# A written order for the last two units of a pipelined attention kernel, and four edits to its opening

## The chip, the cores and the metric

The kernel runs on one core of one Trainium2 chip. The time is that of one execution on the device, in microseconds (us), as the median of several runs. The core's engines are called as the profile calls them: PE (TensorE; PEld are its weight loads), DVE (VectorE), ACT (ScalarE), POOL (GpSimd) and SP (SyncE, which here issues nearly all transfers; SPq is its queue).

## The reference

Two layers over eight sequences of 512 positions and width 128. Each layer is attention with a residual, then a gated two-matrix block with a residual (the second layer rotates queries and keys by position and scales by 128 ** -0.5):

```python
x = x + attention(layernorm(x))      # 16 heads of 8, causal, softmax over 512 keys, output projection
x = x + ffn(layernorm(x))            # below
# ffn: x_prev = x moved down by one position
r = sigmoid((mu_r * x + (1 - mu_r) * x_prev) @ W_r.T)
k = square(relu((mu_k * x + (1 - mu_k) * x_prev) @ W_k.T))
out = r * (k @ W_v.T)
```

## The kernel before

One **unit** is one sequence in one layer: 16 units, `UNITS - 1` = 15 is the last. A software pipeline runs over bodies `u`. A body has four slots `s` of twelve steps `i`; every engine walks the same bodies in its own order, and semaphores tie them together. In body `u` the kernel does, for its different units at once:

- `pass1(u, s)`: scores of a group of four heads, from which DVE takes the row maxima (`row_max`). POOL splits the maxima into three bf16 terms (`split_max`), PE transposes them (`max_t`), ACT copies them to `nmax_t` (`take`), and SP writes them with four small transfers into `aug` (`put_max`, line 308).
- `pass2`: the scores once more, transposed and with the maxima taken off, through a ring of three PSUM banks. ACT applies Exp (`exps`, line 572), POOL zeroes what the mask forbids (`mask`, line 950), and PE multiplies by V (`times_v`, line 412) into the bank `pv`. Group 2 and 3 of unit `u - 1` fall into slots 0 and 1 of body `u`.
- the rest of a unit, a list of small rounds in `ROUNDS`, all through the one PSUM bank `shared`: `onat` (two transpositions of the attention output, each followed by `divide` on DVE), `attn_t`, `oproj`, `add_attn` (DVE, into `x_mid`), the second normalisation (`stats`, `mean_var` on DVE, `inv_std` and, save in the last unit, `normalise_rows` on POOL), `fx_t`, `fk` (then ReLU on ACT and `square` on POOL), `fr` (then tanh on ACT), `fv`, and `use_gate` on DVE.

The two last bodies, 16 and 17, run the same list with whatever is still active. So the feed-forward rounds of unit 14 (`fk`, `fr`, `fv`) stand there between the last products of unit 15, and unit 15's own end follows. Behind every small round of these bodies PE runs three idle matmuls (`keep_warm(3)`, line 349: an identity times itself, 128x512, nobody reads it).

The **head**: DVE takes statistics of unit 0's tiles; POOL makes `rstd`; DVE fills two constant blocks of `aug` (`memset`, line 752), then normalises unit 0 (line 789). PE projects q and k, ACT splits them into bf16 `parts` (`cast_part`, with DVE's `first_rest` between), SP writes them to DRAM as `terms` (`send_terms`, line 284, three transfers for q and three for k, of 384, 256 and 128 KB each) and reads them back in the layout of `aug` (`fetch_terms`, line 296, two transfers for each group of heads). ACT's order there is: both first casts of unit 0, `take` of unit 1's `xn_t`, both second casts of unit 0, then the q and k copies of unit 1. Until the first scores PE fills its time with 40 idle matmuls behind the waits in `pass1` (5 behind each of four, 10 and 10), and one round before them adds three.

## Time and profile before

| | us |
|---|---|
| median of three runs (718.43 to 720.82) | 718.79 |
| the profiled execution itself | 718.79 |
| its span in the trace | 717.0 |
| busy: PE, DVE, ACT, POOL | 648.1, 534.0, 500.7, 456.7 |
| mean granted clock of PE | 0.955 of full |

The span is what the trace holds; 1.79 us of the profiled execution lie around it. A busy share is a mean over the head, the 16 steady bodies and the end, which have different limits, so it doesn't say what an edit in one of them is worth.

### The profile page before, as it was taken

How to read it: one execution, taken by the hardware profiler on the slowest of the kernel's cores; microseconds unless marked ns; L12 is line 12 of the kernel's file. 1: busy time of each engine (PE TensorE's matmuls, PEld its weight loads, DVE VectorE, ACT ScalarE, POOL GpSimd, SP SyncE). 2: the span in 40 equal slices, each digit the busy share in tenths (PEclk: the TensorE clock that was granted, in tenths of full speed). 3: DMA queues.
4: the chain of work that ended last, by engine and by line, in shares of the span. 5: the costliest groups of instructions: out<-in, count | busy, mean ns of one | idle time of the engine just before them, and what ended most of it. 6: DMA issues, size and time to landing. Idle time of an engine off the chain costs nothing.

```text
span 717.0 us, 17119 instructions
## 1 busy us (share of the span) xinstructions
PE 648.1 (90%) x5545; PEld 300.3 (42%) x5545; DVE 534.0 (74%) x2443; ACT 500.7 (70%) x1074; POOL 456.7 (64%) x850
## 2 busy tenths in 40 slices
PE   7898998989899999989898998989899798989985
PEld 2323344444454444444353443434344343444343
DVE  4398787969789797959688695977869588686412
ACT  2247877887878787777776776767777577776820
POOL 7055647585747668685958769586786948645421
PEclk9959999999999999999998999989999899999999
DMA  7532414142231414333132423304332322410200
GB/s 216 155 111 57 140 34 132 47 126 56 63 99 47 133 46 134 76 113 76 47 112 76 135 68 110 85 27 134 76 114 74 96 73 65 133 48 25 79 27 15
DMA packets 52440, 62.38 MB, mean 87 GB/s; under 512 B 5120, under 2 KB 38784, under 8 KB 52224
## 3 DMA queue, kind: packets, MB, share of 16 engines
q1 hardware_dynamic: 52352, 61.30, 28.7%
q8 instruction: 44, 0.72, 0.4%
q14 instruction: 44, 0.36, 0.2%
HBM read 29.03 MB, written 27.26 MB: 79 GB/s over the span
## 4 chain that ended last, share of the span: by engine, by line
PE 51%; POOL 18%; DVE 10%; ACT 7%; issue 7%; SPq 4%; DMA 2%; POOLq 0%; ACTq 0%; DVEq 0%
PE pv L412 13%; PE p L380 9%; PE p L396 5%; DVE spill L723 5%; PE shared L492 5%; POOL xn L983 4%; PE shared L440 3%; PE shared L484 3%; SPq L308 3%; POOL qk_rot L999 3%; POOL qk_rest L995 3%; POOL probs L950 3%; PE shared L460 3%; POOL rstd L962 2%; DMA aug<-nmax_t 2%
## 5 line engine op out<-in xcount | busy, mean ns | idle before, releaser
L723 DVE CUSTOM_DVE_ANT_0 spill<-p,causal 128x128 bf16<-128x128 f32 (+3 forms) x1024 | 439.3, 486 | 123.4 <-PE p L380 121.9
L572 ACT ACTIVATE probs<-p 128x512 f32<-128x512 f32 (+2 forms) x768 | 363.5, 528 | 63.2 <-PE p L396 57.5
L380 PE MATMUL p<-aug 61*128 61x128 bf16 (+3 forms) x1024 | 226.3, 313 | 19.8 <-DVE rmax L723 19.1
L396 PE MATMUL p<-aug 64*128 64x512 bf16 (+3 forms) x1024 | 220.5, 310 | 5.4 <-DMA aug<-nmax_t 3.3
L950 POOL TENSOR_SCALAR_AFFINE_SELECT probs<-probs 128x512 f32<-128x512 f32 x256 | 163.4, 651 | 72.1 <-ACT probs L572 71.8
L412 PE MATMUL pv<-probs,v_aug 128*32 128x512 f32 (+3 forms) x2048 | 195.5, 455 | 0.0
L380 PEld LDWEIGHTS p<-aug 61*128 61x128 bf16 x1024 | 69.4, 95 | 177.7 <-DVE rmax L723 113.9
L723 DVE DVE_READ_ACCUMULATOR2_ANT rmax<- 128x1 f32 x1024 | 84.9, 83 | 0.0
L396 PEld LDWEIGHTS p<-aug 64*128 64x128 bf16 x1024 | 71.3, 95 | 28.6 <-ACT probs L572 10.9
L412 PEld LDWEIGHTS pv<-probs,v_aug 128*32 128x32 f32 x2048 | 40.9, 109 | 53.2 <-issue 35.8
L924 POOL CAST nmax_p<-rmax 128x16 bf16<-128x16 f32 x64 | 13.6, 212 | 68.1 <-DVE rmax L723 67.6
L618 ACT COPY nmax_t<-shared 12x512 bf16<-12x512 bf16 x64 | 36.5, 570 | 24.9 <-PE shared L451 23.4
L1018 POOL TENSOR_TENSOR x_sb<-gated,x_mid 128x512 f32<-128x512 f32 x15 | 19.0, 1265 | 45.8 <-DVE gated L835 45.8
L484 PE MATMUL shared<-fx,w_mix 128*128 128x512 f32 x64 | 34.2, 659 | 6.4 <-ACT fx L627 6.4
L451 PE MATMUL shared<-ident_b,nmax_p 128*12 128x128 bf16 x256 | 25.9, 227 | 12.8 <-POOL nmax_p L941 12.5
L440 PE MATMUL shared<-xn_t,w_all 128*128 128x512 f32 x64 | 36.8, 657 | 0.4 <-ACT xn_t L589 0.2
L1010 POOL TENSOR_TENSOR parts<-qk_rest,parts 128x512 bf16<-128x512 f32 x30 | 34.7, 1159 | 3.0 <-ACT parts L652 3.0
L492 PEld LDWEIGHTS shared<-w_mix,fx 128*128 128x128 f32 x256 | 29.8, 191 | 15.9 <-ACT k_relu L631 15.9
L451 PEld LDWEIGHTS shared<-ident_b,nmax_p 128*12 128x12 bf16 x256 | 17.3, 90 | 43.8 <-issue 24.5
L1008 POOL TENSOR_TENSOR qk_rest<-qk_rot,parts 128x512 f32<-128x512 f32 x30 | 34.1, 1157 | 0.9 <-ACT parts L649 0.9
L492 PE MATMUL shared<-w_mix,fx 128*128 128x128 f32 x256 | 32.8, 281 | 1.9
L649 ACT CAST parts<-qk_rot 128x512 bf16<-128x512 f32 x32 | 19.5, 613 | 19.8 <-POOL qk_rot L999 18.0
(77 smaller groups left out, 689.3 us busy)
## 6 DMA issues: line engine op xcount, KB each, us to landing
aug<-terms SPq DMA_DIRECT2D x128, 192.0 KB, 3.3
terms<-parts SPq DMA_DIRECT2D x32, 384.0 KB, 2.8
terms<-parts SPq DMA_DIRECT2D x32, 256.0 KB, 3.1
terms<-parts SPq DMA_DIRECT2D x32, 128.0 KB, 2.8
aug<-nmax_t SPq DMA_DIRECT2D x256, 3.0 KB
qk_sw<-qk SPq DMA_DIRECT2D x16, 256.0 KB, 3.7
x_sb<-in_x SPq DMA_DIRECT2D x7, 256.0 KB, 7.1
out<-x_sb SPq DMA_DIRECT2D x7, 256.0 KB, 3.2
```

The source lines that it names most:

```text
L380: last = pe.matmul(out[:, n_, :], aug[row:row + MAX_ROW, 0, pair, qt * P:(qt + 1) * P], aug[row:row + MAX_ROW, 1, pair, 0:length], start=T ...
L396: last = pe.matmul(p2[:, i % RING, m * width:(m + 1) * width], aug[row:row + HALF, 1, pair, kt * P:(kt + 1) * P], aug[row:row + HALF, 0, p ...
L412: last = pe.matmul(pv[OW * j:OW * (j + 1), kt * P:SEQ], v_operand(v, kt, g, j), probs[g % 2][:, j, P_OFF[kt]:P_OFF[kt] + SEQ - kt * P], st ...
L440: last = pe.matmul(shared[:, :], weight(v, w), xn_t[v % 2][:, :], start=True, stop=True)
L451: last = pe.transpose(shared_b[0:4 * PARTS, tile_t(t)], nmax_p[:, t, :, :, :].rearrange("p a b k -> p (a b k)"), ident_b[:, :])
L484: last = pe.matmul(shared[:, :], w_mix[:, 1, old, :], fx[:, 1 - old:1 - old + SEQ], start=(old == 0), stop=(old == 1))
L492: last = pe.matmul(shared[:, tile_t(t)], fx[:, at:at + P], w_mix[:, 0, old, :], start=(old == 0), stop=(old == 1))
L572: act.activation(dst, src, ACT.Exp).then_inc(exp_done, 1)
L618: act.copy(nmax_t[:, :], shared_b[0:4 * PARTS, 0:SEQ]).then_inc(taken[name], 1)
L723: last = dve.tensor_tensor_reduce(out=spill[:, g % 2, GH * P * (qt * (qt + 1) // 2) + j * length:GH * P * (qt * (qt + 1) // 2) + (j + 1) * ...
L950: pool.affine_select(out=blk, in_=blk, compare_op=ALU.is_ge, fill=0.0, base=0, pattern=[[0, GH], [1, P]], channel_multiplier=-1).then_inc( ...
L1010: pool.tensor_tensor(parts[:, 2, side, :], qk_rest[:, half], parts[:, 1, side, :], ALU.subtract).then_inc(part2, 1)
```

## The change

The edits are five.

1. After body 15 each engine runs a `finish()` that writes its order out. On PE, unit 15's products come as early as they can, then `onat`, `attn_t` and `oproj` of unit 15, and only then `fk`, `fr` and `fv` of unit 14. The list `TAIL` gives these rounds three PSUM banks (bank 0 is `shared`, 1 and 2 are of the ring `p1`, which is free by then), and `room()` says which; unit 15 has an `x_last` in place of `x_mid`. Idle matmuls stand at four places, 2, 2, 4 and 2 of them, in place of three behind each of nine rounds.
2. For groups 2 and 3 of unit 15 ACT issues two of the four transfers of the maxima, right behind its own copy, and SP the other two (`late`).
3. For unit 0 ACT issues the three transfers of k's terms, and SP those of q.
4. DVE fills the constant blocks of `aug` after it has normalised unit 0.
5. Of the 40 idle matmuls ahead of the first scores 22 stay (3 behind each of four waits, 6, 4).

```diff
+TAIL = [
+    (UNITS - 1, "max_t", 3, 0),
+    (UNITS - 2, "attn_t", 0, 0),
+    (UNITS - 2, "oproj", 0, 0),
+    (UNITS - 2, "fx_t", 0, 0),
+    (UNITS - 1, "onat", 0, 0),
+    (UNITS - 1, "onat", 1, 1),
+    (UNITS - 1, "attn_t", 0, 2),
+    (UNITS - 1, "oproj", 0, 0),
+    (UNITS - 2, "fk", 0, 1),
...
+    (UNITS - 1, "fv", 0, 2),
+]
...
+        def late(v, g):
+
+            return v == UNITS - 1 and g >= 2
...
                 for at, (side, t0, n, part, step) in enumerate(TERM_RUNS):
+                    if v == 0 and side:
+                        break
...
                 for par in range(2):
                     row = HALF * par + MAX_ROW
+                    if par and late(v, g):
+                        break
...
                     for side in range(2):
                         pe.wait_ge(part1, side + 1)
-                        keep_warm(5)
+                        keep_warm(3)
                         pe.wait_ge(part2, side + 1)
-                        keep_warm(5)
+                        keep_warm(3)
                     pe.wait_ge(operands_set, 4)
-                    keep_warm(10)
+                    keep_warm(6)
                     pe.wait_ge(terms_out, 16 * len(TERM_RUNS))
-                    keep_warm(10)
+                    keep_warm(4)
...
+                    if late(v, k):
+                        act.wait_ge(taken[name], v * 4 + (k + 1))
+                        for jj in range(2):
+                            act.dma_start(aug[HALF + MAX_ROW:2 * HALF, 0, 2 * k + jj, :],
+                                          nmax_t[6 + 3 * jj:6 + 3 * jj + PARTS, :]).then_inc(max_in[k], 16)
...
+                if v == 0 and k and side:
+                    act.wait_ge(part0, 2)
+                    act.wait_ge(part1, 2)
+                    act.wait_ge(part2, 2)
+                    for of, t0, n, part, step in TERM_RUNS[PARTS:]:
...
+                        act.dma_start(terms_d[0, of, t0:t0 + n].rearrange("t p n -> p t n"), src).then_inc(terms_out, 16)
...
-                if v == 0 and which == 0:
-                    for par in range(2):
-
-                        ones = slice(HALF * par + HALF // 2, HALF * (par + 1))
-                        dve.memset(aug[ones, 1, :, :].rearrange("p a n -> p (a n)").bitcast(F32), TWO_MINUS_ONES).then_inc(operands_set, 1)
...
                     normalise(v, 0, x_at(v), t)
+                if v == 0 and t == TILES - 1:
+                    for par in range(2):
+
+                        ones = slice(HALF * par + HALF // 2, HALF * (par + 1))
+                        dve.memset(aug[ones, 1, :, :].rearrange("p a n -> p (a n)").bitcast(F32), TWO_MINUS_ONES).then_inc(operands_set, 1)
```

PE's order from the last `pass2` of unit 15 on, before. `shared<-ident,xn` is `fx_t`, `shared<-fx,w_mix` is `fk`, `shared<-w_mix,fx` is `fr`, `shared<-w_v,k_sq` is `fv` (all of unit 14 here), `pv` is `times_v` of unit 15, `shared<-ident,o_t` is `onat`:

```order
L477 MATMUL shared<-ident,xn 128x128 x4
L396 MATMUL p<-aug 128x128 x4
L484 MATMUL shared<-fx,w_mix 128x512 x2
L412 MATMUL pv<-probs,v_aug 32x512 x4
L492 MATMUL shared<-w_mix,fx 128x128 x8
L349 MATMUL p<-ident_b 128x512 x3
L412 MATMUL pv<-probs,v_aug 32x384 x4
L412 MATMUL pv<-probs,v_aug 32x256 x4
L499 MATMUL shared<-w_v,k_sq 128x128 x4
L349 MATMUL p<-ident_b 128x512 x3
L412 MATMUL pv<-probs,v_aug 32x128 x4
```

The same place of the change, where `p` stands for the banks 1 and 2:

```order
L432 MATMUL p<-aug 128x128 x4
L448 MATMUL pv<-probs,v_aug 32x512 x4
L514 MATMUL shared<-ident,xn 128x128 x4
L448 MATMUL pv<-probs,v_aug 32x384 x4
L448 MATMUL pv<-probs,v_aug 32x256 x4
L448 MATMUL pv<-probs,v_aug 32x128 x4
L496 MATMUL shared<-ident,o_t 128x128 x4
L496 MATMUL p<-ident,o_t 128x128 x4
L385 MATMUL p<-ident_b 128x512 x2
L502 MATMUL p<-ident,attn 128x128 x4
L385 MATMUL p<-ident_b 128x512 x2
L508 MATMUL shared<-w_all,attn_t 128x128 x4
```

`fk`, `fr` and `fv` of unit 14 and their idle matmuls are gone from between the products. The rows that follow there are `fk`, `fr`, `fv` of unit 14, four idle matmuls, then `fx_t`, two idle matmuls, `fk`, `fr` and `fv` of unit 15.

POOL's end before: the four masks of group 3 of unit 15, `square` of unit 14 (`k_sq`), `add_ffn` of unit 14 (`x_sb`), the three operations of `inv_std` of unit 15, and its `square`:

```order
L950 AFFINE_SELECT probs<-probs 128x4x128 x4
L1025 TENSOR_TENSOR k_sq<-k_relu 128x512
L1018 TENSOR_TENSOR x_sb<-gated,x_mid 128x512
L959 TENSOR_TENSOR ve<-mv,eps_t 128x4
L960 TENSOR_TENSOR nmean<-zero_t,mv 128x4
L962 TENSOR_TENSOR rstd<-ve,mhalf 128x4
L1025 TENSOR_TENSOR k_sq<-k_relu 128x512
```

and in the change:

```order
L1122 AFFINE_SELECT probs<-probs 128x4x128 x4
L1197 TENSOR_TENSOR k_sq<-k_relu 128x512
L1131 TENSOR_TENSOR ve<-mv,eps_t 128x4
L1132 TENSOR_TENSOR nmean<-zero_t,mv 128x4
L1134 TENSOR_TENSOR rstd<-ve,mhalf 128x4
L1190 TENSOR_TENSOR x_sb<-gated,x_mid 128x512
L1197 TENSOR_TENSOR k_sq<-k_relu 128x512
```

`square` of unit 14 stays ahead of `inv_std` of unit 15, but the `fk` that it needs now stands behind unit 15's `oproj` on PE; `add_ffn` went behind `inv_std`.

ACT in the head before, from the first casts of unit 0 on (`qk_rot` rows of line 602 are unit 1's q and k):

```order
L649 CAST parts<-qk_rot 128x512 x2
L589 COPY xn_t<-shared 128x512
L652 CAST parts<-qk_rest 128x512 x2
L602 ACTIVATE qk_rot<-shared 128x512 x2
L611 COPY v_aug<-shared 128x32x8 x2
L649 CAST parts<-qk_rot 128x512
```

and in the change:

```order
L747 CAST parts<-qk_rot 128x512 x2
L682 COPY xn_t<-shared 128x512
L750 CAST parts<-qk_rest 128x512 x2
L758 DMA terms<-parts 128x3x512
L758 DMA terms<-parts 128x2x512
L758 DMA terms<-parts 128x512
L695 ACTIVATE qk_rot<-shared 128x512 x2
L704 COPY v_aug<-shared 128x32x8 x2
L747 CAST parts<-qk_rot 128x512
```

Three transfers now stand between unit 0's second casts and unit 1's q and k.

## Rows read from the trace of the kernel before

**Rows 1.** Chain of work that ended last, in the head: start us, us, what.

```profile
23.40 9.28 PE p L349 x43
```

**Rows 2.** Head, timeline: start, duration, engine, line, out<-in; in brackets idle time and releaser.

```profile
5.33 1.02 POOL L962 TENSOR_TENSOR rstd<-ve,mhalf 128x4 f32<-128x4 f32 x1
...
7.57 1.76 DVE L752 MEMSET aug<- 32x2048 f32 x1 [0.48 <-issue]
...
10.66 0.63 PE L433 MATMUL shared<-ident,xn 128*128 128x128 f32 x4 [2.25 <-DVE xn L789]
...
15.22 1.73 POOL L983 TENSOR_SCALAR xn<-x_sb,nmean,rstd 128x128 f32<-128x128 f32 x4 [0.22 <-POOL rstd L962]
...
17.75 0.58 ACT L589 COPY xn_t<-shared 128x512 f32<-128x512 f32 x1
...
18.23 1.14 ACT L652 CAST parts<-qk_rest 128x512 bf16<-128x512 f32 x2
...
18.89 1.29 DVE L807 TENSOR_TENSOR parts<-qk_rest,parts 128x512 bf16<-128x512 f32 x2 [0.27 <-ACT parts L652]
```

**Rows 3.** Head, SP's queue: how long issuing one transfer takes.

```profile
22.25 0.81 SPq L284 DMA_DIRECT2D terms<-parts  x1
...
26.30 0.43 SPq L296 DMA_DIRECT2D aug<-terms  x1
```

**Rows 4.** Transfers: the one issued at 26.30, its size, us from issue to landing.

```profile
aug<-terms SPq DMA_DIRECT2D x1, 192.0 KB, 4.5
```

**Rows 5.** Busy us (instructions) by stretch: PE, PEld, DVE, ACT, POOL; then granted clock.

```profile
669.00:692.00 23.00, 21.71 (x182) 9.69 (x182) 3.92 (x16) 14.21 (x31) 11.07 (x23) 1.00 0.25 70
```

**Rows 6.** Chain, from unit 14's `fk` to the copy of `pv`.

```profile
683.16 1.96 PE shared L484 x4
...
686.11 1.98 PE shared L492 x16
...
689.96 1.09 PE shared L499 x8
...
691.69 0.40 PE pv L412 x8
...
692.17 0.59 ACT o_t L580
```

**Rows 7.** Chain, the end of unit 15.

```profile
693.96 0.44 DVE attn L776
...
697.49 1.14 PE shared L471 x8
...
701.23 0.98 POOL rstd L962
...
705.16 3.06 PE shared L484 x4
...
708.96 2.06 PE shared L492 x16
...
711.85 1.14 PE shared L499 x8
...
713.12 0.70 DVE gated L835
```

**Rows 8.** PE's timeline: `fx_t` of unit 15.

```profile
703.43 0.66 PE L477 MATMUL shared<-ident,xn 128*128 128x128 f32 x4 [4.17 <-DVE xn L789]
```

**Rows 9.** One stretch of the head: PE's busy us, clock, DMA share, GB/s.

```profile
22.00:23.00 1.00, 0.88 (x7) 1.00 1.10 383
```

**Rows 10.** SP's queue, the last transfer of unit 15's last maxima.

```profile
674.75 0.64 SPq L308 DMA_DIRECT2D aug<-nmax_t  x1
```

**Rows 11.** Waits of ACT from 664 to 683: us in total, times, longest.

```profile
ACT probs L572 <- PE p L396: 2.0, 8, 0.4
```

**Rows 12.** POOL's timeline: masks of group 3, and `square` of unit 15.

```profile
681.56 1.23 POOL L950 TENSOR_SCALAR_AFFINE_SELECT probs<-probs 128x512 f32<-128x512 f32 x2
...
709.05 1.04 POOL L1025 TENSOR_TENSOR k_sq<-k_relu 128x512 f32<-128x512 f32 x1 [6.84 <-ACT k_relu L631]
```

More of the change, by code:

```diff
@@ L439, in shared_round @@
                         pe.wait_ge(before[0], due(pe, before[1]))
-                    last = pe.matmul(shared[:, :], weight(v, w), xn_t[v % 2][:, :], start=True, stop=True)
+                    last = pe.matmul(out, weight(v, w), xn_t[v % 2][:, :], start=True, stop=True)
                 elif name == "vproj":
@@ L444, in shared_round @@
                     for t in range(TILES):
-                        last = pe.matmul(shared[:, tile_t(t)], xn_t[v % 2][:, tile_t(t)], weight(v, 2), start=True, stop=True)
+                        last = pe.matmul(out[:, tile_t(t)], xn_t[v % 2][:, tile_t(t)], weight(v, 2), start=True, stop=True)
                 elif name == "max_t":
@@ L459, in shared_round @@
                         for bank in range(BANKS):
-                            last = pe.transpose(shared[:, tile_t(2 * n + bank)], o_t[:, bank, tile_t(2 * k + n)], ident[:, :])
+                            last = pe.transpose(out[:, tile_t(2 * n + bank)], o_t[:, bank, tile_t(2 * k + n)], ident[:, :])
                 elif name == "attn_t":
+                    pe.wait_ge(taken["onat"], (v + 1) * NAT)
                     if before:
@@ L470, in shared_round @@
                     for t in range(TILES):
-                        last = pe.matmul(shared[:, tile_t(t)], attn_t[:, tile_t(t)], weight(v, 3), start=True, stop=True)
+                        last = pe.matmul(out[:, tile_t(t)], attn_t[:, tile_t(t)], weight(v, 3), start=True, stop=True)
                 elif name == "fx_t":
@@ L596, in take @@
                         act.wait_ge(made[name], due(act, v + 1))
-                        act.copy(qk[:, half], shared[:, :]).then_inc(taken[name], 1)
+                        act.copy(qk[:, half], src).then_inc(taken[name], 1)
                     else:
@@ L621, in take @@
                     act.wait_ge(made[name], due(act, v + 1))
-                    act.copy(attn_t[:, :], shared[:, :]).then_inc(taken[name], 1)
+                    act.copy(attn_t[:, :], src).then_inc(taken[name], 1)
                 elif name == "fx_t":
@@ L695, in body, with finish @@
                                 take(u + 2, "kproj", 0)
+            def finish():
+                exps(UNITS - 1, 2, 0)
+                exps(UNITS - 1, 2, 1)
+                exps(UNITS - 1, 2, 2)
+                exps(UNITS - 1, 2, 3)
+                exps(UNITS - 1, 2, 4)
+                take(UNITS - 1, "max_t", 3)
+                exps(UNITS - 1, 2, 5)
+                exps(UNITS - 1, 2, 6)
+                exps(UNITS - 1, 2, 7)
+                take(UNITS - 2, "attn_t", 0)
+                exps(UNITS - 1, 2, 8)
+                exps(UNITS - 1, 2, 9)
+                exps(UNITS - 1, 2, 10)
+                out_copy(UNITS - 1, 1)
+                exps(UNITS - 1, 2, 11)
+                exps(UNITS - 1, 3, 0)
+                exps(UNITS - 1, 3, 1)
+                exps(UNITS - 1, 3, 2)
+                exps(UNITS - 1, 3, 3)
+                exps(UNITS - 1, 3, 4)
+                exps(UNITS - 1, 3, 5)
+                exps(UNITS - 1, 3, 6)
+                exps(UNITS - 1, 3, 7)
+                exps(UNITS - 1, 3, 8)
+                exps(UNITS - 1, 3, 9)
+                exps(UNITS - 1, 3, 10)
+                exps(UNITS - 1, 3, 11)
+                take(UNITS - 2, "fx_t", 0)
+                out_copy(UNITS - 1, 3)
+                take(UNITS - 1, "attn_t", 0)
+                take(UNITS - 2, "fk", 0)
+                take(UNITS - 2, "fr", 0)
+                take(UNITS - 1, "fx_t", 0)
+                take(UNITS - 1, "fk", 0)
+                take(UNITS - 1, "fr", 0)
             run(act, body)
+            finish()
         @block.vector
@@ L1095, in body, with finish @@
                                 mask(u, 1, 1)
+            def finish():
+                split_max(UNITS - 1, 3)
+                mask(UNITS - 1, 1, 2)
+                mask(UNITS - 1, 1, 3)
+                mask(UNITS - 1, 2, 0)
+                mask(UNITS - 1, 2, 1)
+                mask(UNITS - 1, 2, 2)
+                mask(UNITS - 1, 2, 3)
+                inv_std(UNITS - 2, 1)
+                normalise_rows(UNITS - 2, 1, 0)
+                normalise_rows(UNITS - 2, 1, 1)
+                normalise_rows(UNITS - 2, 1, 2)
+                normalise_rows(UNITS - 2, 1, 3)
+                mask(UNITS - 1, 3, 0)
+                mask(UNITS - 1, 3, 1)
+                mask(UNITS - 1, 3, 2)
+                mask(UNITS - 1, 3, 3)
+                square(UNITS - 2)
+                inv_std(UNITS - 1, 1)
+                normalise_rows(UNITS - 1, 1, 0)
+                normalise_rows(UNITS - 1, 1, 1)
+                normalise_rows(UNITS - 1, 1, 2)
+                normalise_rows(UNITS - 1, 1, 3)
+                add_ffn(UNITS - 2)
+                square(UNITS - 1)
+                add_ffn(UNITS - 1)
             run(pool, body)
+            finish()
 def kernel(**inputs):
```

180 lines of the change are left out of this document (137 added, 43 removed).

## Prediction

> **What bounds the kernel now.** I read the chain that ended last first, at both ends of the span, since the change touches only those; then the timelines of the engines beside it.
>
> In the head the chain lies on PE: 43 idle matmuls in a row from 23.40, and the first scores at 32.68 [rows 1], 0.216 us each. They are no work, so the question is what would hold PE without them. Three things stand ahead of them. DVE's second constant block runs 7.57 to 9.33, though `rstd` of unit 0 is there at 6.35; PE idles 2.25 us for the normalised tiles and starts at 10.66 [rows 2]. POOL normalises unit 1 only from 15.22 to 16.95, behind its own constant blocks, and ACT's copy of unit 1's transposed tiles at 17.75 stands in ACT's order ahead of the second casts at 18.23; DVE's last subtractions then end at 20.18 [rows 2]. And the first transfer pair back into `aug`, which the first scores need, has its second half issued at 26.30 [rows 3], landing 4.5 us later, at 30.8 [rows 4]. So 1.9 us of the idle matmuls are pure delay, and the rest covers the transfer.
>
> In the 23 us from 669 to 692 PE is busy 21.71, ACT 14.21 [rows 5]: PE bounds, and 1.96 + 1.98 + 1.09 us of its work are unit 14's `fk`, `fr` and `fv`, which stand ahead of the last product; that ends at 692.09 [rows 6]. From there on everything is one thread: `divide` ends the first time at 694.40, `oproj` at 698.63, `rstd` at 702.21, `fx_t` follows at 703.43 after PE idled 4.17 us, `fk` takes 3.06, `fr` and `fv` end at 712.99 [rows 7, 8]. Here PE has nothing to do for long, while unit 14's work could have waited for this.
>
> **The change, part by part.** *Products of unit 15 first.* Between 683.16 and 692.09 stand unit 14's three rounds, 5.03 us [rows 6], and two triples of idle matmuls, 6 x 0.216 = 1.3 us [rows 1]. 6.3 of the 8.9 us leave. What stays are the products, 2.6 us, and they need POOL's masks of group 3. POOL takes two from 681.56, 0.62 each [rows 12]; the other two wait today for exponentials that stand behind ACT's `fx` copy. That copy now comes last, so four masks in a row end at 684.0. PE can start at 682.2 with the first: 2.6 us of products and 0.67 of `fx_t` of unit 14 end at 685.5, 6.6 earlier than 692.09. **-6.6.**
>
> *ACT issues two of four maxima transfers for groups 2 and 3.* The trace shows no issue on ACT. SP's of the same form takes 0.64 [rows 10]. Two with their gap hold ACT 1.35 us each time, between `max_t` and the exponentials of steps 5 to 7. Behind group 2's, the ring of three banks and ACT's waits for PE, 2.0 us in eight pieces [rows 11], take it up. Behind group 3's, the exponentials that are held are followed by unit 14's `attn_t` copy, and so by its `oproj`, its second normalisation on POOL and then the masks of group 3. All of this is in-order, so I pass the 1.35 on nearly whole: **+1.3**. What it buys is a landing 1.3 us earlier, when PE waits for the landing a few tenths at most. Bounds: 0, if ACT's slack takes it up, and 2.6, if SP and ACT slow each other to twice the time; I take the value of the row.
>
> *`onat` in two banks.* From ACT's copy of `pv` at 692.17 [rows 6] to the end of the first `divide` it is 2.23 us, and the second transposition with its `divide` adds 1.6 [rows 7]. Now the second transposition runs while DVE divides, so the second adds 0.85, DVE's own part (twice 0.4). **-0.75.**
>
> *Unit 14's rounds behind unit 15's `oproj`.* PE has them done in 1.96 + 2.0 + 1.14 = 5.1 us. But POOL's order keeps unit 14's `square` ahead of unit 15's `inv_std`. Today `rstd` ends 3.58 us after `oproj` [rows 7]. Now: `fk` 1.96, ReLU 0.6 [an ACT copy of rows 6], `square` 1.04 [rows 12], handovers 0.3, and then the three small operations, whose last takes 0.98 [rows 7], together 1.33: 5.25 us after `oproj`. **+1.65.** `fr` and `fv` of unit 14 and four idle matmuls are over some 0.4 us before unit 15's tiles are normalised, so they delay nothing, by little.
>
> *`fx_t` and `fk` of unit 15.* Today the clock falls in the 4.17 us without work [rows 8]: `fk` takes 3.06 where unit 14's took 1.96 [rows 6, 7], and three slow idle matmuls stand ahead of it. From the end of the normalisation at 703.39 to the end of `fk` it is 4.83 us. With the gap filled: 0.67 for `fx_t`, 0.59 for ACT's copy, 0.25 of handovers, 1.96: 3.5. **-1.35.**
>
> *`fr` and `fv` in banks of their own.* Today `fr` waits for the ReLU to leave the bank and `fv` for the tanh: 4.77 us from the end of `fk` to 712.99 [rows 7]. Now `fr` goes beside ReLU and `square` (0.6 + 1.04 + handovers, under its 2.06), then `fv` 1.14: 3.25. **-1.5.** The rest, `gated` at 713.12 to the end of the span, 3.9 us, stays.
>
> The end: -6.6 + 1.3 - 0.75 + 1.65 - 1.35 - 1.5 = **-7.25**.
>
> *Head.* Moving DVE's blocks lets PE take unit 0's tiles 2.25 us earlier, but the second casts still wait for unit 1's copy at 17.75 in ACT's order, which POOL sets [rows 2]; nothing of it arrives. DVE's blocks now stand ahead of unit 1's statistics: they end about 13.45, when POOL is free for them at 13.7, a cover of 0.2 us; without it the lack passes to 15.22. **0.**
>
> ACT issuing k's terms: in the second from 22 to 23 the DMA engines move 383 GB/s, at full share [rows 9], on the transfers that SP issued alone. Earlier issue only lengthens their queue: **0** for the landing. The Trainium skill, DMA: Bandwidth & Descriptors, "Issuing engines are not separate DMA queues", says that transfers from several engines share sixteen DMA engines and that only issue time is saved; the trace agrees with its 383 GB/s on one queue, and by the rule the part could bring at most the issue time of three transfers, under 2 us, where by the row it brings none. On ACT it costs: three issues of 0.43 to 0.81 [rows 3], say 1.9 us from 20.2 on, ahead of unit 1's q copy, which today starts at 19.70. Then copy, k projection, copy, v projection (0.6 + 1.1 + 0.6 + 1.14, handovers 0.3) bring PE to 25.85 instead of 23.40. Behind it 3 + 22 idle matmuls take 5.4: 31.2, against 32.68. The landing at 30.8 is just covered. **-1.5.** Bounds: -1.9, where the landing itself decides, and 0 (below).
>
> Sum: -8.75 on the span of 717.0: 708.25. The profiled execution took 718.79, 1.79 more than its span, and equals the median, so I say **710.0**.
>
> **The rivals.**
> *The clock falls in the head.* With the tiles earlier, PE is through unit 0's projections near 13.5 (my estimate, 2.25 us less than now and some idle matmuls faster) and has nothing until POOL's tiles at 16.95 [rows 2], 3.5 us. At the end of the kernel 4.17 idle us were followed by a `fk` of 3.06 [rows 7, 8]. If the level of 1.2 GHz lasts into the idle matmuls, up to half of the 25 take twice their time, +1.5 to +2.7: the head's gain is gone, **711.7**. For it speaks the row, against it that 7 us with work lie between. The Trainium skill, TensorE: Matmul & The Clock Gate, "What's actually happening", has it that an idle array goes back to half rate and that work releases it; by it this rival is possible and would show as long idle-matmul rows before 31.
> *ACT's issues cost the path nothing*, the exponentials catch up within ACT's 2.0 us of waits [rows 11]: 717.0 - 10.1 + 1.8 = **708.7**.
> *Unit 14's end holds unit 15's.* The cover of 0.4 us fails, or unit 1's 0.2 us in the head; each tenth goes to the end. With 1 us: **711.0**.
> *Slower.* An issue on ACT could cost far more than on SP. Five of them bear on the path (three in the head, two behind the last maxima). The gain without them is 717.0 to about 706; at 0.64 us they cost 3. To lose all it takes 2.3 us and more for each; from about 2.7 each on: **722**. Nothing in SP's rows is above 0.81 here.
> *It doesn't do what it says:* the products don't close up, since masks or exponentials hold them as long as `fk` did. Then 4 us less: **714**.
>
> **How the numbers follow.** My forecast 0.58, clock in the head 0.17, free issues 0.13, unit 14 holds 0.05, no closing up 0.04, slower 0.03. The first four span 708.7 to 711.7; with the bounds of ACT's issues (another +1.3 or, in the head, -0.4) I take **707.6 to 713.0**. A run tells 0.3% (2.2 us) from no change: faster 0.95, same 0.02, slower 0.03.
>
> **What would show it.** In the changed trace: ACT's copy of `pv` (the second of its kind for unit 15) at 685 to 686 in the span's time less the head's gain; unit 14's `square` directly ahead of unit 15's three small POOL operations; `fk` of unit 15 at 1.96 us with a full clock; `fr` without a wait behind it; first scores at 31.2; casts of unit 0 still at 18.23; three issues on ACT of 0.4 to 0.8. I am wrong if PE's products still wait at 683 to 690, if the two issues of the last group hold ACT for much more or less than 1.35 us, or if the 636 us between change their pace at all, since no order in them is touched.

## The result, and the profile after

| | before | changed |
|---|---|---|
| median, us | 719.46 | 714.52 |
| lowest to highest, runs | 718.43 to 720.82, 8 | 711.87 to 716.18, 8 |
| span of the profiled execution | 717.0 | 712.9 |
| mean granted clock of PE | 0.955 | 0.958 |

The ratio is 0.9925, with a 95% interval of 0.9911 to 0.9939: 5.4 us faster, where the forecast was 8.8 with a range that ended at 713.0. The direction was right; the time lies outside the range. One execution of k2 below took 834.25 us, a slow one: it counts in k2's median and not in its ratio.

The chain of work that ended last in the changed kernel, from the copy of `pv` on, answers to [rows 6, 7]:

```profile
690.73 0.59 ACT o_t L672
...
695.11 1.16 PE shared L508 x8
...
698.83 1.04 POOL k_sq L1197
...
700.19 0.97 POOL rstd L1134
...
703.79 2.00 PE p L521 x4
...
707.71 1.17 PE p L536 x8
709.01 0.70 DVE gated L980
```

L508 is `oproj` of unit 15, L521 its `fk`, L536 its `fv`. `k_sq` (unit 14's `square`) stands ahead of `rstd`, as the order showed. `fk` takes 2.00 us in place of 3.06. From the copy of `pv` to `gated` it is 18.28 us, before 20.95. But the copy itself is at 690.73, only 1.44 us earlier than the 692.17 of [rows 6]; the forecast wanted it at 685 to 686.

Why it is late stands on the timeline of the same kernel, ACT's and PE's rows around the last two sets of maxima (start, duration; in brackets the idle time ahead and what ended it). ACTq is ACT issuing transfers:

```profile
665.89 2.19 ACTq L715 DMA_DIRECT2D aug<-nmax_t  x2
...
668.12 2.23 ACT L664 ACTIVATE probs<-p 128x384 f32<-128x384 f32 x5 [2.27 <-issue]
668.67 0.39 PE L432 MATMUL p<-aug 64*128 64x256 bf16 x2 [1.47 <-ACT probs L664]
...
671.49 1.77 PE L448 MATMUL pv<-probs,v_aug 128*32 128x512 f32 x8
...
675.55 1.49 ACTq L715 DMA_DIRECT2D aug<-nmax_t  x2
677.09 1.26 ACT L664 ACTIVATE probs<-p 128x384 f32<-128x384 f32 x3 [1.57 <-issue]
677.63 0.39 PE L432 MATMUL p<-aug 64*128 64x256 bf16 x2 [1.71 <-ACT probs L664]
...
679.43 1.77 PE L508 MATMUL shared<-w_all,attn_t 128*128 128x128 f32 x8
...
681.88 1.69 PE L448 MATMUL pv<-probs,v_aug 128*32 128x512 f32 x8
```

The exponentials stand still for 2.27 and 1.57 us while ACT issues, PE idles 1.47 and 1.71 us for them, and rows on PE that take 1.07 (`pv`) and 1.16 (`oproj`) elsewhere take 1.7 to 1.8 after it. From the copy to `nmax_t` of group 2 to that of group 3 it is 9.68 us, before 7.49: the stall behind group 2 costs 2.2 us. The single issues, in the chain of work of the same stretch:

```profile
665.89 1.48 ACTq L715
667.40 0.67 ACTq L715
...
675.55 0.68 ACTq L715
676.26 0.78 ACTq L715
```

And the clock, by stretches of two us (length; busy us and instructions of PE, PEld, DVE, ACT, POOL; granted clock; DMA share, GB/s):

```profile
667.00:669.00 2.00, 0.53 (x4) 0.20 (x3) 1.79 (x6) 0.88 (x3) 0.00 (x0) 1.00 0.02 6
...
671.00:673.00 2.00, 2.00 (x10) 0.26 (x9) 0.79 (x4) 1.26 (x3) 0.85 (x5) 0.51 0.00 0
...
681.00:683.00 2.00, 2.00 (x13) 0.43 (x12) 1.62 (x6) 1.40 (x4) 0.64 (x1) 0.50 0.99 286
```

In the first PE has 0.53 us of work; in the two others it is busy throughout, at the lower of its two levels.

The head, timeline of the changed kernel, answers to [rows 1, 2]:

```profile
13.70 1.29 DVE L949 TENSOR_TENSOR qk_rest<-qk_rot,parts 128x512 f32<-128x512 f32 x2 [0.41 <-ACT parts L747]
13.80 0.66 POOL L1132 TENSOR_TENSOR nmean<-zero_t,mv 128x4 f32<-128x4 f32 x1
14.41 1.46 POOL L1134 TENSOR_TENSOR rstd<-ve,mhalf 128x4 f32<-128x4 f32 x1
16.09 1.75 POOL L1155 TENSOR_SCALAR xn<-x_sb,nmean,rstd 128x128 f32<-128x128 f32 x4 [0.22 <-POOL rstd L1134]
17.89 1.12 PE L469 MATMUL shared<-ident,xn 128*128 128x128 f32 x4 [4.79 <-POOL xn L1155]
...
19.09 0.59 ACT L682 COPY xn_t<-shared 128x512 f32<-128x512 f32 x1 [4.91 <-PE shared L469]
...
21.64 2.27 ACTq L758 DMA_DIRECT2D terms<-parts  x3
...
24.03 0.60 ACT L695 ACTIVATE qk_rot<-shared 128x512 f32<-128x512 f32 x1 [3.31 <-issue]
24.68 2.07 PE L476 MATMUL shared<-xn_t,w_all 128*128 128x512 f32 x2 [2.46 <-ACT qk_rot L695]
...
34.23 0.50 PE L416 MATMUL p<-aug 61*128 61x128 bf16 x6
```

Beside DVE's subtraction POOL's `nmean` for unit 1 takes 0.66 us and its `rstd` 1.46, where they took 0.20 and 1.01 before, so unit 1's tiles come 0.87 us later than the 15.22 of [rows 2]. PE idles 4.79 us for them, and its first row after that is slow. ACT's three issues (0.40, 0.56, 1.25 us by the chain) hold unit 1's q copy until 24.03; its k projection takes 2.07 where 1.1 is full clock. First scores: 34.23, where the forecast had 31.2 and before was 32.61. The bodies gave 1.0 of these 1.6 us back: `nmax_t` of group 2 is at 665.28, before at 664.63.

### The profile page after: what moved, and what is told of

It is laid out like the page before. It is cut to its first block, busy times and chain, and to the rows that moved or that the text cites. A ratio compares the mean times of both kernels' runs of the same rounds, so it can differ in the third digit from the quotient of the medians.

```text
span 712.9 us, 17058 instructions
## 1 busy us (share of the span) xinstructions
PE 636.9 (89%) x5507; PEld 297.4 (42%) x5507; DVE 534.0 (75%) x2443; ACT 500.4 (70%) x1074; POOL 458.8 (64%) x850
## 4 chain that ended last, share of the span: by engine, by line
PE 45%; POOL 23%; DVE 9%; ACT 8%; issue 7%; SPq 4%; DMA 2%; ACTq 1%; POOLq 0%; DVEq 0%
PE pv L448 12%; PE p L416 9%; DVE spill L867 5%; POOL xn L1155 5%; PE p L432 5%; PE shared L529 4%; POOL probs L1122 4%; POOL rstd L1134 3%; PE shared L476 3%; SPq L340 3%; ACT probs L664 3%; POOL qk_rot L1171 3%; POOL qk_rest L1167 3%; PE shared L496 2%; DMA aug<-nmax_t 2%
## 5 line engine op out<-in xcount | busy, mean ns | idle before, releaser
L529 PEld LDWEIGHTS shared<-w_mix,fx 128*128 128x128 f32 x240 | 28.0, 191 | 15.0 <-ACT k_relu L729 14.5
L1134 POOL TENSOR_TENSOR rstd<-ve,mhalf 128x4 f32<-128x4 f32 x32 | 33.1, 1034 | 0.0
L521 PE MATMUL shared<-fx,w_mix 128*128 128x512 f32 x56 | 28.1, 625 | 5.4 <-ACT fx L725 5.3
L529 PE MATMUL shared<-w_mix,fx 128*128 128x128 f32 x240 | 30.7, 281 | 1.8
```

The lines of the kernel that those rows point to most:

```text
L529: last = pe.matmul(out[:, tile_t(t)], fx[:, at:at + P], w_mix[:, 0, old, :], start=(old == 0), stop=(old == 1))
L1134: pool.tensor_tensor(rstd[which][:, :], ve[which][:, :], mhalf[:, :], ALU.pow).then_inc(ln_rstd[which], 1)
```

## The experiments

Two intervals of each profile carry most of it: the start of the first scores, and the time from ACT's `nmax_t` of unit 15 (group 2 or 3) to the copy of its last `pv`. Ratios are to the kernel before on the same chip, with 95% intervals.

| kernel | median | ratio | first scores | g2 to `pv` | g3 to `pv` |
|---|---|---|---|---|---|
| before | 719.46 | | 32.61 | 27.54 | 20.05 |
| changed | 714.52 | 0.9925 (0.9911 to 0.9939) | 34.23 | 25.45 | 15.77 |
| k1: SP issues all maxima | 710.13 | 0.9864 (0.9840 to 0.9887) | 32.39 | 20.84 | 13.35 |
| k2: SP issues k's terms | 712.46 | 0.9891 (0.9865 to 0.9916) | 30.36 | 24.93 | 15.05 |
| k3: constant blocks first again | 712.77 | 0.9904 (0.9881 to 0.9927) | 33.14 | 24.82 | 15.03 |
| k4: the order of the end alone | 709.99 | 0.9860 (0.9838 to 0.9883) | 33.98 | 20.82 | 13.33 |
| k5: idle matmuls in the head's gap | 715.86 | 0.9948 (0.9930 to 0.9967) | 33.91 | 24.84 | 15.05 |
| k6: before, with ACT issuing maxima | 723.12 | 1.0050 (1.0031 to 1.0070) | 32.68 | 31.42 | 21.74 |
| k7: SP issues everything | 707.08 | 0.9835 (0.9812 to 0.9858) | 30.32 | 20.86 | 13.36 |
| k8: ACT issues for group 3 only | 714.23 | 0.9924 (0.9906 to 0.9942) | 32.92 | 25.37 | 17.87 |
| k12: k7 with 40 idle matmuls | 711.90 | 0.9883 (0.9866 to 0.9899) | 34.69 | 20.85 | 13.35 |
| k9: k7, unit 0's casts first | 704.84 | 0.9792 (0.9776 to 0.9808) | 27.48 | 20.85 | 13.36 |
| k10: k7, `inv_std` first in the end | 707.90 | 0.9836 (0.9816 to 0.9856) | 32.11 | 20.85 | 13.36 |
| k11: k9 and k10 together | 705.12 | 0.9805 (0.9791 to 0.9818) | 27.59 | 20.84 | 13.35 |
| k13: k8, PE's gap filled | 714.11 | 0.9917 (0.9895 to 0.9939) | 34.32 | 23.22 | 15.72 |
| k14: k7, 1.56 us of copies, g3 | 710.62 | 0.9870 (0.9850 to 0.9891) | 31.84 | 22.39 | 14.89 |
| k15: k7, 2.3 us of copies, g3 | 711.73 | 0.9891 (0.9876 to 0.9906) | 31.25 | 25.05 | 17.55 |
| k16: k7, 1.56 us of copies, g2 and g3 | 709.57 | 0.9864 (0.9847 to 0.9880) | 30.62 | 23.40 | 15.78 |

The last two columns are steady to some hundredths wherever ACT isn't held (20.82 to 20.86 and 13.33 to 13.36, seven kernels). Where ACT is held they vary: the changed kernel, k2, k3 and k5 have the same end, and 25.45 in one stands beside 24.82 to 24.93 in the three others. First scores vary by a us and more between executions: k4's head is that of the kernel before, and has 33.98 for 32.61. Each of these columns is one execution, while the medians and ratios are of several executions.

### Which part costs: k1, k2, k3, k4

SP issues the maxima of all groups:

```diff
         def late(v, g):
-            return v == UNITS - 1 and g >= 2
+            return False
```

> The changed kernel, but SP issues all four transfers of the last unit's maxima again. Theory A (ACT's two issues per group stall the exponentials, PE waits 1.5 and 1.7 us for them and its clock then falls): the copy of pv comes some 4.8 us earlier against the first row maxima, the whole is 4 to 5 us shorter than the changed kernel, about 709.5 to 710.5 for a time of the changed kernel of 714.5. Theory B (the stalls are from the new order itself, since masks and exponentials bound it): within 1 us of the changed kernel. Theory C (only the issue time counts, no clock): 2.5 to 3 us shorter.

SP issues k's terms too, as before, ACT still two of the maxima's transfers:

```diff
-                    if v == 0 and side:
-                        break
...
-                if v == 0 and k and side:
...
-                        act.dma_start(terms_d[0, of, t0:t0 + n].rearrange("t p n -> p t n"), src).then_inc(terms_out, 16)
```

> The changed kernel, but SP issues k's terms of unit 0 again. Theory A (ACT's three issues of 2.3 us together hold the q copy of unit 1, and PE behind it): first scores at 34.2 become 31.5 to 32.5, the time 0.5 to 2.5 us shorter. Theory B (the fallen clock and POOL's late normalisation set the head, ACT's issues are covered): first scores within 0.5 us of 34.2, time unchanged. Landing of the terms the same to 0.3 us in both.

DVE's constant blocks stand ahead of the normalisation again:

```diff
+                if v == 0 and which == 0:
+                    for par in range(2):
...
-                if v == 0 and t == TILES - 1:
-                    for par in range(2):
```

> The changed kernel, but DVE fills its constant blocks ahead of unit 0's normalisation again. Theory A (moving them opened a gap of 4.8 us on PE, after which the clock is at half, and put DVE's subtractions beside POOL's small operations, which took 0.66 and 1.46 us instead of 0.20 and 1.02): POOL's normalisation of unit 1 back at 15.2, PE at full clock from 17 to 23, first scores at 31.2 to 31.9 instead of 34.2. Theory B (the gap is harmless): first scores at 34 or later. In the time 0 to 2.5 us shorter by A, within 0.5 by B; the middle of the kernel took back 1.2 us of the head's loss before, so the time may show less than the head.

None of the edits but the written order (k1's, k2's and k3's edits together, and the 40 idle matmuls):

```diff
-                        keep_warm(3)
+                        keep_warm(5)
...
-                    keep_warm(6)
+                    keep_warm(10)
...
-                    keep_warm(4)
+                    keep_warm(10)
```

> The kernel before with the written order of the last two units alone: head as before, SP issues everything. Theory A: copy of pv at 685.5 to 686.0 (692.17 before), span about 708.8 to 709.5, time 8 us shorter than before, about 711. Rival (the order of the last products gains little without the early landing of the maxima): 3 to 5 us shorter than before.

The order alone gives the whole of the gain and more: 1.4%, 10.1 us of 719.3. Without ACT's transfers of the maxima (k1) the interval to `pv` falls from 25.45 to 20.84, and the median by 4.4. The same place in k1, where SP issues (timeline):

```profile
675.63 1.16 PE L508 MATMUL shared<-w_all,attn_t 128*128 128x128 f32 x8
...
677.56 1.07 PE L448 MATMUL pv<-probs,v_aug 128*32 128x512 f32 x8
```

Both rows are at full clock. Without ACT's issues in the head (k2) the time falls by 2.4 us, and k7 against k1 below gives 2.1 for the same edit; in both pairs the intervals overlap. With the constant blocks ahead again (k3) it falls by 1.5, and k12 against k4, with SP issuing everything in both, gives 1.7; here too the intervals overlap in both pairs, so that the times alone don't show a cost of this edit.

### ACT's issues alone, and all of them gone: k6, k7

k6 is the kernel before with only this added behind ACT's copy, and the two transfers taken from SP:

```diff
+                    if v == UNITS - 1 and k >= 2:
+                        act.wait_ge(taken[name], v * 4 + (k + 1))
+                        for jj in range(2):
+                            act.dma_start(aug[HALF + MAX_ROW:2 * HALF, 0, 2 * k + jj, :],
+                                          nmax_t[6 + 3 * jj:6 + 3 * jj + PARTS, :]).then_inc(max_in[k], 16)
```

> The kernel before with one edit alone: ACT issues two of the four maxima transfers of the last unit's groups 2 and 3. Theory A (ACT's issues cost the end 4 to 4.6 us whatever the order of the rounds): slower than before by 3 to 4.5 us, about 723; clock at half after each stall. Rival (the cost exists only in the written order): within 1 us of before, 719 to 720.

k7 is the changed kernel with k1's and k2's edits, and no others.

> The changed kernel with SP issuing everything, in the head and at the end; all other edits stay. If the two costs of ACT's issues are separate, they add: first scores at 30.4 to 31 as in the run with SP's terms, from the last-but-one maxima copy to the copy of pv 20.8 us as in the run with SP's maxima, time 707.5 to 709. Rival: the middle of the kernel takes the head's gain back, and the time stays at 710.

k6 is the one kernel slower than before: 3.6 us, and the interval to `pv` is 3.9 longer than before's. So the issues cost this much whatever the order of the end is. By the ratios k7 is 6.5 us faster than the changed kernel.

### One stall or two, and a warm gap: k8, k5

```diff
-            return v == UNITS - 1 and g >= 2
+            return v == UNITS - 1 and g == 3
```

> The changed kernel, with ACT issuing only for group 3, SP all four of group 2. By the stalls in the changed trace (1.47 us idle behind group 2, where pass 1 and DVE's maxima wait too, 1.71 behind group 3, and a fallen clock behind both) half of the 4.4 us comes back: time about 712 to 712.5. If group 2's stall is taken up by ACT's waits, as I had forecast, nothing comes back: 714 to 714.5. If group 3's is the harmless one, nearly all comes back: 710.5.

Timeline of k8:

```profile
671.77 2.18 ACTq L715 DMA_DIRECT2D aug<-nmax_t  x2
...
674.54 0.40 PE L432 MATMUL p<-aug 64*128 64x256 bf16 x2 [2.40 <-ACT probs L664]
...
677.36 2.07 PE L508 MATMUL shared<-w_all,attn_t 128*128 128x128 f32 x8
...
680.11 1.79 PE L448 MATMUL pv<-probs,v_aug 128*32 128x512 f32 x8
```

Half the issues, and nothing came back: the pair behind group 3, 1.49 us as the second pair, takes 2.18 as the first. The first transfer of this form takes 1.48 or 1.49 us to issue in all seven profiles that have one; the next ones 0.67 to 0.78. And 4.5 us are lost behind a stall of 2.26, so its length alone isn't the whole price.

In the head, 21 idle matmuls behind unit 0's k projection in place of 3:

```diff
-                                    keep_warm(3)
+                                    keep_warm(21 if name == "kproj" and u + dv == 0 else 3)
```

> The changed kernel with 18 more idle matmuls behind unit 0's k projection, in the 4.8 us in which PE has nothing. Theory A (the clock falls for this gap and costs): unit 1's q and k projections at 1.1 us each instead of 1.5 to 2.1, v's at 1.1, first scores at 32.0 to 32.7 instead of 34.2, time 0.5 to 1.5 us shorter. Theory B (the clock is covered by ACT's issues, which set the q copy at 23.4 to 24.0 in any case): first scores within 0.5 us, time the same.

PE's gap ahead of unit 1's tiles shrank from 4.79 to 0.89 us and unit 1's q projection took 1.10. But the kernel is not faster (715.86, by the ratio 1.7 us slower, with intervals that overlap): ACT's issues made the next gap. Timeline of k5:

```profile
24.25 1.85 PE L476 MATMUL shared<-xn_t,w_all 128*128 128x512 f32 x2 [3.11 <-ACT qk_rot L695]
```

### Where the 4.5 us go: k13 to k16

k13 is k8 with ten idle matmuls where PE would wait:

```diff
+                keep_warm(10)
                 pass2(UNITS - 1, 2, 8)
```

> The kernel in which ACT issues two transfers for group 3 alone (and k's terms), with ten idle matmuls on PE in the gap of 2.40 us that its stall makes, ahead of the scores of step 8. Without them the copy of the last pv came 17.87 us after ACT's last nmax_t, where SP issuing all gave 13.35: 4.5 us for one stall of 2.26. Theory A: the stall passes on whole (2.2 to 2.8) and the rest, about 1.7, is matmuls at the low clock after the gap (a pv group of 1.79 where 1.07 is full). Then with the gap filled all rows after it are at full clock, the interval is 15.6 to 16.4 and the median 1.5 to 2 us lower, 712.5. Rival B: the clock has no part, the later rows are long since the transfers slow the memory ports; then the interval stays at 17.5 to 18.1 and the pv group behind it at 1.8.

k14 is k7, and ACT spends the time on copies into spare space, with no transfer. k15 has four and a quarter of them, k16 three behind each of groups 2 and 3:

```diff
                     act.copy(nmax_t[:, :], src.bitcast(BF16)[0:4 * PARTS, 0:SEQ]).then_inc(taken[name], 1)
+                    if v == UNITS - 1 and k == 3:
+                        for spare in (xn_t[0][:, :], qk_rot[:, 0:SEQ], qk_rot[:, SEQ:2 * SEQ]):
+                            act.copy(spare, xn_t[1][:, :])
```

> No transfer is issued by ACT anywhere; behind its last nmax_t ACT does three copies of 128x512 into spare space, 1.45 us together, the length that the prediction took for two issues. Against SP's kernel (copy of the last pv 13.35 us after the last nmax_t). Theory A: the forecast's rule was right (a stall of that length passes on whole, +1.3 to +1.7, clock stays full), only the length was taken too small; interval 14.7 to 15.1, median 708.5. Rival B: any stall there makes PE's clock fall and costs about double its length: 16 to 16.5, median 710. Rival C: ACT's slack takes it up: 13.4 to 13.8.

> As the one with three copies, but four and a quarter, about 2.2 us, the time that the two issues held ACT when they were the first. Theory A: it is the time on ACT's queue that costs, with the clock falling after PE's gap of 2.4 us: interval 17.3 to 18.1, as with the issues (17.87), median 711.3. Rival B: the transfers themselves cost part of it (they collide with SP's or with the engines' reads): the interval is 15.4 to 16.2.

> Three copies of 1.45 us together behind nmax_t of group 2 and of group 3. From nmax_t of group 2 to the copy of the last pv it is 20.86 us without them and 25.45 in the changed kernel, whose stalls are 2.27 and 1.57. Theory A: both stalls pass on, +2.7 to +3.3, interval 23.6 to 24.2. Rival B, the prediction's view that behind group 2 the ring of three banks takes it up: as with group 3 alone, +1.3 to +1.7 or what that run shows, 22.2 to 22.6.

PE's rows behind the stall, timelines, first k13:

```profile
676.23 2.33 PE L385 MATMUL p<-ident_b 128*128 128x512 bf16 x10
...
680.51 1.15 PE L508 MATMUL shared<-w_all,attn_t 128*128 128x128 f32 x8
...
682.16 1.06 PE L448 MATMUL pv<-probs,v_aug 128*32 128x512 f32 x8
```

k14:

```profile
675.06 0.39 PE L430 MATMUL p<-aug 64*128 64x256 bf16 x2 [1.59 <-ACT probs L662]
...
676.86 1.16 PE L506 MATMUL shared<-w_all,attn_t 128*128 128x128 f32 x8
```

k15:

```profile
673.27 0.39 PE L430 MATMUL p<-aug 64*128 64x256 bf16 x2 [2.31 <-ACT probs L662]
...
675.17 2.07 PE L506 MATMUL shared<-w_all,attn_t 128*128 128x128 f32 x8
...
677.93 1.93 PE L446 MATMUL pv<-probs,v_aug 128*32 128x512 f32 x8
```

k16, the gap behind group 2 and `oproj` behind group 3:

```profile
664.78 0.39 PE L430 MATMUL p<-aug 64*128 64x256 bf16 x2 [0.37 <-ACT probs L662]
...
674.18 2.05 PE L506 MATMUL shared<-w_all,attn_t 128*128 128x128 f32 x8
```

The four take the price apart:
- **The clock.** With the gap filled (k13) PE was granted 1.00 from 676 to 683, where k8 has 0.50 from 677 to 681, and the interval is 15.72 in place of 17.87, though ACT stalls as long (2.27). 2.15 of the 4.5 us were matmuls at the low clock, and 2.37, about the stall, remain. The median (714.11, expected 712.5) doesn't show it: first scores came at 34.32 in this profile, 1.4 later than in k8's.
- **ACT's time, not the transfer.** Copies of 2.3 us (k15) cost 4.20, the issues of 2.26 (k8) 4.52.
- **A stall of about the forecast's length behind group 3** (k14, 1.56 us) costs 1.54 and leaves the clock up. This is the forecast's rule, and nearly its size.
- **Behind group 2** the ring takes a stall of 1.56 up: in k16 `nmax_t` of group 3 follows 7.62 us after that of group 2, in k7 7.50.
- **Both stalls at this length** (k16, the case that was forecast) cost 2.54 together, between the two theories stated before the run. `oproj` behind group 3 is slow there after the same gap of 1.59 us that left it at full clock in k14, and that stall costs 2.42.

Whether the clock falls behind a gap of this size is not settled by the kernel. k3 has the changed kernel's end, and the same gap of 1.71 us behind group 3, but `oproj` at full clock behind it. Timeline of k3:

```profile
676.58 0.39 PE L432 MATMUL p<-aug 64*128 64x256 bf16 x2 [1.71 <-ACT probs L664]
...
678.38 1.16 PE L508 MATMUL shared<-w_all,attn_t 128*128 128x128 f32 x8
```

So it is in k2, k5 and k6. Of the seven profiles with a stall of 1.56 to 1.57 us there, five stay at full clock (k2, k3, k5, k6, k14; the interval from group 3 on is 1.5 to 1.7 longer than without a stall) and two don't (changed, k16; 2.4 longer). What decides it was not tried. The halves that k13 and k8 give are one profile each as well, but k15 agrees with k8.

### Going on from k7: k12, k9, k10, k11

k12 is k7 with the numbers of idle matmuls of k4.

> The run with SP issuing everything (707.1, first scores at 30.3), with 40 idle matmuls again ahead of the first scores instead of 22. If the idle matmuls were the only thing that the head's edits gain by, first scores move back by 3.9 us to 34.2 and the time to 710 to 711. If the landing of the terms bounds instead, less than 1 us.

The 18 idle matmuls are worth 3.5 us by the ratios (4.8 by the medians). k9 is k7 with both of unit 0's second casts ahead of ACT's copy of unit 1's tiles, and 4 idle matmuls in the waits in place of 22:

```diff
-                            if i == 6:
+                            if i == 6 and u != -1:
                                 take(u + 2, "xn_t", 0)
...
                                 cast_part(u + 1, 1, 1)
+                                if u == -1:
+                                    take(u + 2, "xn_t", 0)
```

> The run with SP issuing everything, and in the head ACT makes unit 0's second casts ahead of its copy of unit 1's tiles, which waits for POOL; idle matmuls behind the waits 1, 1, 1, 1, 0, 0. The casts no longer wait for 17.8 but come near 14.5, the terms go out near 16 instead of 19.7, land near 22 and come back by 26.5. PE is through unit 1's projections near 25, so first scores at 26.0 to 27.0 instead of 30.3: 3 to 4 us shorter, time 703 to 704.5. If PE's projections at a fallen clock decide, 27.5 and 704.5. Rival: POOL and DVE now work on the same tiles at once and unit 1 comes 1 to 2 us later, 28.5 and 705.5.

Timeline of k9:

```profile
14.84 1.22 ACT L748 CAST parts<-qk_rest 128x512 bf16<-128x512 f32 x2 [0.24 <-DVE qk_rest L941]
...
16.36 3.29 SPq L312 DMA_DIRECT2D terms<-parts  x6
...
27.48 0.49 PE L414 MATMUL p<-aug 61*128 61x128 bf16 x6 [0.37 <-DMA aug<-terms]
```

The terms leave at 16.36 in place of 19.71 (k7), and the first scores wait for nothing but their landing. With k11 it is the fastest of all kernels here, 2.1% below before. k9 moves the casts and takes out 18 more idle matmuls at once, and no run has the casts moved with the constant blocks in their old place, so how much each brings is not shown.

In k10 POOL does `inv_std` of unit 15 ahead of unit 14's `square`, and PE `fx_t` of unit 15 ahead of unit 14's `fv`, with three idle matmuls where there were four and two:

```diff
+                inv_std(UNITS - 1, 1)
                 square(UNITS - 2)
-                inv_std(UNITS - 1, 1)
```

> The run with SP issuing everything, and at the end POOL makes unit 15's rstd ahead of unit 14's square, and PE unit 15's fx_t ahead of unit 14's fv. By the changed kernel's chain, in which rstd ends 4.9 us after oproj instead of 3.6, and by fv's 1.1 us that then stands ahead of fk: from oproj to fk 6.6 to 6.7 us instead of 7.5, 0.8 to 0.9 shorter, time 706.2. Rival: unit 14's end becomes late for unit 15's square, and nothing or less is gained.

> Both of the last two edits together. If they add: 702.5 to 703.5, faster than the changed kernel of 714.5 by 11 us and than the kernel before by 16.

From the copy of `pv` to `gated` it is 17.75 us in k10 and 17.76 in k11, where k7 and k9 have 18.28 and 18.27: half a us is won. POOL is done with `rstd` 3.59 us after `oproj` again, as before, in place of 4.89, which wins 1.3. But now `square` runs from 695.77 to 696.81, just where DVE normalises unit 15. Timeline of k10:

```profile
695.77 1.04 POOL L1186 TENSOR_TENSOR k_sq<-k_relu 128x512 f32<-128x512 f32 x1
...
695.84 1.91 DVE L917 SCALAR_TENSOR_TENSOR xn<-x_last,mv,rstd 128x128 f32<-128x128 f32 x4 [1.50 <-POOL rstd L1123]
```

In k7 the same row takes 1.14, so 0.77 goes back. The medians (707.90 and 707.08, 705.12 and 704.84) don't resolve the half us, and k11 stays 1.6 us above the upper end of what was expected of it.

## Why the prediction was wrong, step by step

The steps stand in the prediction's order. I use the kernels before, k4, k12, k7, k2 and changed as a ledger: each adds one edit, and the ratios turn into -10.1, +1.7, -3.5, +4.0 and +2.4 us, each uncertain by about 2.

- **What bounds the kernel**, and that only the two ends change: right for the steps; the pace of the bodies varied by some us (last section).
- **Products first, -6.6:** right. 27.54 to 20.82 (k4) is 6.72.
- **ACT's issues at the end, +1.3, bounds 0 and 2.6: this step failed.** They cost 4.4 (k1), 4.0 (k7 against k2) and 3.6 us (k6). Two things were wrong in it. The first is the length: I took every issue at the 0.64 of SP's row [rows 10], and ACT's first takes 1.48, so the first pair stalls ACT for 2.27. That is more than the ring takes up: the stall behind group 2, put at nothing, costs 2.2 (`nmax_t` to `nmax_t` 9.68 for 7.49), while one of 1.56 costs 0.12 there (k16). The second is the clock, which falls behind the gaps that the stalls open on PE; in k8, with one stall of 2.26 behind group 3, k13 puts this at half of the price, and in the changed kernel the stall of 1.57 there costs 2.4, where five profiles at full clock have 1.5 to 1.7. So even with both stalls at about the forecast's length (k16) the price was 2.54, near the upper bound. The upper bound was SP's time doubled and had no clock in it, though the same text had the fallen clock after 4.17 idle us in its rows [rows 7, 8].
- **`onat` in two banks, -0.75:** right; from the copy of `pv` to `attn_t`'s copy 3.75 us, before 4.59: -0.84.
- **`square` ahead of `inv_std`, +1.65:** right; from the end of `oproj` to the end of `rstd` 4.89 us against 3.58, +1.3. Undoing it (k10) brings only 0.5, for the reason given there.
- **`fx_t` and `fk`, -1.35; `fr` and `fv`, -1.5:** right: 4.83 to 3.46, and 4.77 to 3.09. With the two steps above, the end after the copy of `pv` is 2.67 us shorter (forecast 1.95).
- **Moving the constant blocks, 0 with a cover of 0.2 us:** the delay that I had ruled out is there in the traces; its price, +1.5 to +1.7 by the ratios, is within what the pairs of runs can't tell from nothing. DVE's blocks did end in time (11.97, statistics after), the blocks themselves cost nothing. But unit 0's q and k came earlier, and so DVE's `qk_rest` fell on the very 1.3 us in which POOL works for unit 1: 13.70 beside 13.65 to 15.87, where before it was at 17.33. In 10 of the 14 profiles with the blocks moved, POOL's normalisation of unit 1 began at 15.88 to 16.39; in the 4 where POOL was just ahead, at 15.15 to 15.27; in the 4 with the blocks in the old place, at 15.22 to 15.44. The cover I looked at was that of the blocks; the one that went was that of the step they released. The Trainium skill, SBUF — State Buffer, "Who interferes with whom", has it that a VectorE instruction with two inputs in SBUF contends with a GpSimd one that reads SBUF, over ports that the two engines share. The trace agrees: `nmean` takes 0.66 for 0.20 and `rstd` 1.46 for 1.01, while DVE's row keeps its 1.29.
- **k's terms issued by ACT:** the landing came no earlier, as said: it was there at 31.5, 10.5 us after SP's first issue of terms, and in k7, with SP alone, 10.6 us after it. The price on ACT was 2.27 us of issues, forecast 1.9, and a slow k projection (granted clock 0.61 from 24 to 26 us and 0.54 from 26 to 28); k2 and k7 put the whole at 2.4 and 2.1 us, and the forecast had PE 2.45 later for it. 18 idle matmuls fewer give 3.5, forecast 3.9. So the head as a whole cost about 0.6 us (1.7 - 3.5 + 2.4), where the forecast had it gain 1.5; most of this difference is the constant blocks, if their 1.7 is real.
- **The sum.** Against the forecast the ledger has ACT's issues at the end 2.7 us worse (4.0 for 1.3), the constant blocks 1.7 and the idle matmuls 0.4 worse, and the order of the end 1.5 better (10.1 for 8.6): 3.3 us, the whole miss within its errors. ACT's issues are the largest term of it.
- **The rivals.** "The clock falls in the head" (0.17) took place: PE idled 4.79 us from 13.1 on, and from 18 to 20 it was granted 0.50, before 1.00. But the 25 idle matmuls behind the projections ran at full clock (5.56 us); the slow rows were projections and two triples of idle matmuls ahead of them. It was priced into the head alone, at 711.7; k5 shows that filling that one gap brings nothing while ACT makes the next. "Slower", by dear issues, had the right cause and not the size: it needed 2.3 us for each of five issues on the path, some 11.5, and ACT's issues cost 4.0 at the end and 2.4 in the head. That nothing in SP's rows was above 0.81 held for the rows that I had read; the same trace has SP's first transfer of the maxima at 0.83 and a last one of terms at 1.06 (rows below). "Issues cost nothing" fell with k6. "Unit 14 holds unit 15" fell: `fx_t` waits 0.43 us for DVE and none for `fv`. "The products don't close up" fell with k4.

SP's rows, chain of the kernel before:

```profile
42.42 0.83 SPq L308
43.30 0.65 SPq L308
...
49.30 1.06 SPq L284
```

The Trainium skill, TensorE: Matmul & The Clock Gate, "What's actually happening", has it that the clock has two levels, half and full, and that activity releases the full one. The profiles agree on the levels: the stretches above that lie wholly at one level were granted 1.00 and 0.50 or 0.51. The slow rows took about 1.8 times the fast ones (2.07 to 1.16, 1.93 to 1.07).

## What to carry to other kernels

A transfer issue that is moved to a compute engine is that engine's time: price the first one of its form apart, and ask whether PE will have a gap behind it after which its clock falls, which here doubled the bill in the one case that was taken apart (k8 and k13). When a step is moved earlier, look at what its users will now run beside, on DVE and POOL above all, not only at whether the moved step itself ends in time. A place that took up nearly all of a stall of 1.56 us (0.12 left) passed one of 2.27 on nearly whole (2.2), and another passed 1.56 on whole and 2.26 at twice its length, so a price is only good near the length from which it was taken.

## What the runs showed of the hardware

- The first transfer of the maxima that ACT issues takes 1.48 to 1.49 us and the second 0.67, in seven profiles, whether it is behind group 2 or group 3. SP's first of them takes 0.83 and its later ones 0.64 to 0.70, why ACT's first costs more was not tried. The three of the head took 0.40, 0.56 and 1.25, with no dear first. Why the last one is long was not tried either; SP's last of the same form took 1.06 at 49.30 in the kernel before, and the DMA engines were at full share when ACT's was issued (372 GB/s from 22 to 24).
- PE's granted clock fell to 0.50 behind gaps in which PE was idle for only 1.2 us (k6, behind group 2), 1.5 us (changed) and 2.4 us (k8), with work on both sides. A gap of 1.59 to 1.71 us was followed by full clock in five profiles and by the low one in two, also with the same code around it.
- Small POOL operations are stretched beside a DVE operation with two inputs in SBUF (`nmean` 0.20 to 0.66), and DVE's normalisation beside a POOL one (1.14 to 1.91, k10). In the first case POOL paid and in the second DVE, in each the one whose row began later.
- The time from the first scores to `nmax_t` of group 2 is nearly the same instructions in every kernel and varies from 629.6 to 634.1 us. It goes in part with the granted clock: from 300 to 350 us into the execution it was 1.00 in k11, k7 and the changed kernel (629.6, 631.1, 631.1) and 0.93 in k9, k10 and k5 (634.1, 633.7, 634.0). But k2, k8, k15 and k16 have 0.93 to 0.94 there with 630.8 to 631.7. What sets it was not tried, so it stays open. Such a spread hides an edit worth under a us; the interval at the end is the better measure where ACT isn't held.
